# Counts that begin at zero, other norm and start-up steps, and other slots in the delta stage of a two-layer kernel

## The chip, the cores and the metric

The kernel runs on all 8 cores of one Trainium2 chip, each core the same program. The metric is device time in microseconds of the slowest core. TensorE (PE in rows) does matrix products, VectorE (DVE) and GpSimd (POOL) elementwise work, ScalarE (ACT) activations by tables, and SyncE (SP) issues the transfers.

## What is computed

Four sublayers with residual sums over x of 4 x 512 x 256. In short, from the reference:

```python
x = x + _L0_attn_ref(_layernorm(x), ...)   # gated memory: conv, silu, l2 norms, associative scan
x = x + _L0_ffn_ref(_layernorm(x), ...)    # causal attention, then 16 experts, top 4, shared expert
x = x + _L1_attn_ref(_layernorm(x), ...)   # gated delta rule, 16 heads of 128
x = x + _L1_ffn_ref(_layernorm(x), ...)    # silu(gate) * up, down
```

The third holds most of the time. With q, k, v from projections, a short convolution and silu, and the decay g from two products and a softplus, each head runs

```python
S = S * ge_t[..., None]
kv = einsum('bhk,bhkv->bhv', k_t, S)
upd = (v_t - kv) * b_t[..., None]
S = S + einsum('bhk,bhkv->bhkv', k_t, upd)
o_t = einsum('bhk,bhkv->bhv', q_t, S) * scale
# then o * rsqrt(mean(o*o) + EPS) * o_norm_w * silu(gate_o), and the product with Wo
```

## The kernel before

One program goes through stages: ln0, memory, ln1, attention, rms2, experts, ln2, delta, ln3 and ffn. A stage is a block in which each engine has its own instruction list, written out by hand; engines meet only through semaphores.

**Counts.** A `Tally` (L117 on) is a semaphore with a step per turn. `at(turn, n)` gives the value to wait for. So that waits on turns before the first are met, `prime` (L130) raises each semaphore by four turns' worth; every engine primes the semaphores it gives at the start of a stage, one instruction each. The memory stage has 20 on ScalarE, 15 on VectorE, 14 on TensorE and 1 on GpSimd; attention 6, 5, 5 and 4; experts 5, 3, 3 and 2; delta 23, 16, 13 and 10; the last ffn 2, 1, 3 and 0.

**Norm stages** (`norm_stage`, L152). TensorE multiplies with the mean matrix (L202), VectorE centres (L241), ScalarE squares (L217), TensorE takes the mean of the squares (L208), ScalarE loads the table of logarithm and exponential (L219) and makes the scale (L222, L224), VectorE applies it (L249). TensorE has fill matmuls (`fill`, L149), products of a spare tile with itself that nobody reads: four before the first variance product, one after it and fourteen after the second. rms2 has no centring.

**Start.** SP issues X, the constant matrices, small and vec (L2162 to L2165); ScalarE waits for all four and copies from the matrices into the spare tile (L2174).

**The delta stage** (L1480 to L2102) works on pairs of heads in ten turns. In each turn three parts are interleaved: A projects and prepares a pair (A runs in turns 0 to 7), B builds the chunks' triangular inverses for the pair before (turns 1 to 8), C runs the recurrence over chunks and the output of the pair before that (turns 2 to 9). Turns 2 to 7 have all three and are called steady. A turn has steps s, and in a step the parts come in sub-steps k = 0, 1, 2; `turns` (L1427) walks through them in an order that each engine gives as a string, and work that can be placed freely sits in tables of slots (s, k): LIN (projections on TensorE, L1513), TAKE (their results out of the banks on ScalarE, L1729 and L1732), SILU, SUM (L1518), NORM, SQUARE, TIMES_BETA (GpSimd, L2059), DECAY (ScalarE, L1777), and SPLIT_HIGH and SPLIT_LOW, which make two parts of the next pair's weights (ScalarE L1683, GpSimd L2031).

Part B's chain in a step is: product at L1544/L1548, turn-over at L1556, ScalarE's copy ts (L1789), product zl (L1574), ScalarE's copies z (L1802), product tl (L1583), VectorE's update of tm (L1974). Part C's chain for a chunk is rl (L1624), VectorE's r (L1990), ul (L1634), ScalarE's u (L1830), sl (L1643), VectorE's state (L2001), and for output chunks the products L1650 and L1651. At its end stand o, its norm (L1841 to L1847, L2011), the gate's silu (L1820), GpSimd's product with the gate (L2100) and the output product wl (L1666).

Of the kernel before, what the change touches and what calls it, by code (L numbers as in the profile page):

```python
# [28 lines left out]
F32 = mybir.dt.float32  # L29
# [7 lines left out]
P = 128  # L37
B, T, C = 4, 512, 256
# [78 lines left out]
AHEAD = 4  # L117


class Tally:  # L120
# [31 lines left out]
def norm_stage(nc, name, K, src, dst, centred, eps_col, weight_col=None, first=0, mask_padding=False, parts=None, then=None, fills=(4, 1, 14)):  # L152
# [8 lines left out]
    with ExitStack() as ctx:  # L161
# [33 lines left out]

        @block.tensor
# [71 lines left out]
def memory_stage(nc, K, X, XN, w, w_in):  # L268
# [3 lines left out]
    with ExitStack() as ctx:  # L272
# [51 lines left out]
        def _(pe):  # L324
            for x in pe_gives:
                x.prime(pe)
# [55 lines left out]
        def _(act):  # L382
            for x in act_gives:
                x.prime(act)
# [51 lines left out]
        def _(pool):  # L436
            for x in pool_gives:
                x.prime(pool)
# [7 lines left out]
        def _(dve):  # L446
            for x in dve_gives + [conv_step]:
                x.prime(dve)
# [73 lines left out]
def attention_stage(nc, K, HID, XN, parts):  # L522
# [4 lines left out]
    with ExitStack() as ctx:  # L527
# [44 lines left out]
        def _(pe):  # L572
            for x in (lin, scored, turned, pv_done, o_lin):
                x.prime(pe)
# [100 lines left out]
        def _(act):  # L675
            for x in (got, expd, o_high, qk_high, v_high, wo_high):
                x.prime(act)
# [88 lines left out]
        def _(pool):  # L766
            for x in (normed, qk_low, v_low, wo_low):
                x.prime(pool)
# [47 lines left out]
        def _(dve):  # L816
            for x in (maxed, inverted, spread, added, o_low):
                x.prime(dve)
# [83 lines left out]
def swiglu_stage(nc, name, K, X, XN, weights, first):  # L902
# [7 lines left out]
    with ExitStack() as ctx:  # L910
# [16 lines left out]
        def _(pe):  # L927
            for x in (gate_lin, up_lin, used):
                x.prime(pe)
# [27 lines left out]
        def _(act):  # L957
            for x in (silud, up_got):
                x.prime(act)
# [8 lines left out]
        def _(dve):  # L968
            made.prime(dve)
# [10 lines left out]
def experts_stage(nc, K, X, XN, weights, HID, parts):  # L980
# [14 lines left out]
    with ExitStack() as ctx:  # L995
# [56 lines left out]
        def _(pe):  # L1052
            for x in (gate_lin, up_lin, used):
                x.prime(pe)
# [44 lines left out]
        def _(act):  # L1099
            for x in (silud, up_got, up_high, down_high, hid_high):  # L1100
                x.prime(act)
# [54 lines left out]
        def _(pool):  # L1156
            for x in (up_low, down_low):
                x.prime(pool)
# [29 lines left out]
        def _(dve):  # L1188
            for x in (made, weighed, hid_low):
                x.prime(dve)  # L1190
# [95 lines left out]
def delta_stage(nc, K, X, XN, parts, W, dram):  # L1286
# [25 lines left out]
    LIN = ((0, 0), (0, 1), (0, 2), (1, 0), (1, 1), (2, 0), (2, 1), (3, 0), (3, 1), (4, 2), (5, 1), (6, 0), (6, 2), (7, 0), (7, 2), (8, 1))  # L1312

    TAKE = ((0, 0), (0, 1), (0, 2), (1, 0), (1, 2), (2, 1), (3, 0), (3, 1), (4, 2), (5, 0), (5, 1), (6, 2), (7, 0), (7, 1), (8, 0), (8, 1))
# [12 lines left out]


    SPLIT_HIGH = {(2, 0): D_G, (6, 0): D_K, (7, 1): D_V, (7, 2): D_Q, (8, 2): D_F2}
    SPLIT_LOW_POOL = {(3, 0): D_G, (8, 0): D_Q, (8, 1): D_F2}  # L1330
    SPLIT_LOW_DVE = {(8, 0): D_V, (8, 1): D_K}
    FREE_AFTER = {D_Q: K0, D_K: V0, D_V: G0, D_F2: QS0, D_G: GT0 + PB}
    with ExitStack() as ctx:
# [141 lines left out]
        def _(pe):  # L1475
            for x in given["pe"]:
                x.prime(pe)
# [113 lines left out]
            def Cp(i, s, k):  # L1591
# [18 lines left out]
                if 0 <= ci < NC_:  # L1610
# [7 lines left out]
                    if k == 0 and ci > 0:  # L1618
# [7 lines left out]
                        spare(i, 1)  # L1626
                    if k == 1:
# [9 lines left out]
                        spare(i, 1)  # L1637
                    if k == 2:
                        pe.wait_ge(*c_u.at(i, ci + 1))
                        if ci < NC_ - 1:  # L1640
# [4 lines left out]
                            if ci < OC0:  # L1645
                                spare(i, 1)
# [686 lines left out]
```

## Time and profile before

| | us |
|---|---|
| time, median of 3 runs (953.02 to 954.21) | 953.48 |
| the profiled execution, its own time | 956.53 |
| its span on the slowest core, core 4 | 954.8 |
| spans of the other cores | 942.0 to 951.0 |
| TensorE busy on core 4 | 865.4 (91%) |
| VectorE busy | 612.8 (64%) |
| ScalarE busy | 573.1 (60%) |
| GpSimd busy | 516.5 (54%) |

The mean granted clock of TensorE is 0.962 on core 4 and 0.968 to 0.980 on the others. On core 4 the memory stage begins with TensorE at 22.16, the delta stage at 412.06, its steady turns run from 501.4 to 843.3 in turns of about 57.0, turn 8 to 891.8, turn 9 to 920, and the last ffn ends the span. Busy shares are means over stages with different limits, so what an edit is worth has to be read where it lies. In the rows below an idle time in brackets is that of the engine ahead of the row, with what ended it.

### The profile page before, as it was taken

What the parts mean: (1) busy time and instruction counts of PE and PEld (TensorE: products, weight loads), DVE (VectorE), ACT (ScalarE), POOL (GpSimd) and SP (SyncE); (2) the same over time, 40 slices, a digit from 0 to 9 for tenths busy, and PEclk for the clock granted to TensorE, in tenths of its full rate; (3) what the DMA queues carried; (4) which work ended last, traced back from release to release, by engine and by line L of the source; (5) the groups of instructions that cost most, each with busy time, mean ns of one, the idle gap of its engine ahead of it and who ended that gap; (6) DMA issues with size and microseconds to landing.
All of it is one profiled execution on the core that took longest, in us unless ns stands there. A gap on an engine that the chain in (4) does not pass through costs nothing. (4 is left out here: it accounts for less than half of the span.)

```text
span 954.8 us, 16434 instructions; the slowest of 8 cores (942.0 to 954.8 us)
## 1 busy us (share of the span) xinstructions
PE 865.4 (91%) x4941; PEld 698.0 (73%) x4941; DVE 612.8 (64%) x1291; ACT 573.1 (60%) x1277; POOL 516.5 (54%) x754
## 2 busy tenths in 40 slices
PE   5976999999969999966899999999999999989878
PEld 3425777777747888743778888888888888879656
DVE  2643555555535988476879787887978888755221
ACT  2755555555536666467585866768686685845332
POOL 0012555555304766223978787787877778786100
PEclk9977999999988999997999999999999999999899
DMA  5201245121003322043100101010010100000000
GB/s 147 74 1 72 86 180 194 48 62 47 1 0 104 94 66 61 1 119 118 40 14 23 53 23 63 23 31 33 24 62 24 63 5 30 2 12 1 1 0 12
DMA packets 20134, 48.07 MB, mean 50 GB/s; under 512 B 4656, under 2 KB 7856, under 8 KB 19152
## 3 DMA queue, kind: packets, MB, share of 16 engines
q1 hardware_dynamic: 20048, 47.02, 15.5%
q8 instruction: 42, 0.69, 0.3%
q14 instruction: 44, 0.36, 0.1%
HBM read 46.68 MB, written 0.33 MB: 49 GB/s over the span
## 5 line engine op out<-in xcount | busy, mean ns | idle before, releaser
L2088 POOL TENSOR_TENSOR dl_kq<-dl_kq,dl_dec 128x256 f32<-128x256 f32 x112 | 81.6, 729 | 71.8 <-PE dl_k L1548 71.8
L1548 PE MATMUL dl_k<-dl_kq,dl_ks 128*128 128x128 f32 (+1 forms) x896 | 110.6, 275 | 2.9 <-POOL dl_ks L2091 2.0
L1548 PEld LDWEIGHTS dl_k<-dl_kq,dl_ks 128*128 128x128 f32 x896 | 106.4, 192 | 4.8 <-issue 2.7
L1513 PE MATMUL dl_a<-XN_part,dl_w_part 128*128 128x512 f32 (+2 forms) x384 | 83.7, 356 | 8.0 <-DVE dl_yq L1895 5.1
L804 POOL TENSOR_TENSOR att_prob<-att_prob,att_inv 128x128 f32<-128x128 f32 (+1 forms) x64 | 45.5, 720 | 66.6 <-DVE att_inv L833 66.6
L2091 POOL TENSOR_TENSOR dl_ks<-dl_ks,dl_dec 128x256 f32<-128x256 f32 x112 | 80.7, 721 | 0.0
L1802 ACT ACTIVATE dl_z<-dl_t 64x128 f32<-64x128 f32 x192 | 52.0, 271 | 36.3 <-PE dl_t L1574 32.7
L1513 PEld LDWEIGHTS dl_a<-XN_part,dl_w_part 128*128 128x128 f32 x384 | 59.3, 192 | 18.1 <-DVE dl_yq L1895 7.1
L1974 DVE TENSOR_TENSOR dl_tm<-dl_tm,dl_t 128x256 f32<-128x256 f32 x112 | 46.0, 415 | 38.0 <-PE dl_t L1583 36.4
L1166 POOL TENSOR_TENSOR moe_up_part<-moe_up,moe_up_part 128x512 fp32r<-128x512 f32 x25 | 35.9, 1440 | 57.1 <-ACT moe_up_part L1108 57.1
L1574 PEld LDWEIGHTS dl_t<-dl_tm,dl_mt 128*128 128x128 f32 x384 | 47.4, 190 | 21.0 <-issue 14.1
L1574 PE MATMUL dl_t<-dl_tm,dl_mt 128*128 128x128 f32 x384 | 53.6, 282 | 9.1 <-ACT dl_ts L1789 8.5
L592 PE MATMUL att_lin<-XN_part,att_qk_part 128*128 128x512 f32 x192 | 53.2, 416 | 6.5 <-POOL att_qk_part L784 6.5
L827 DVE CUSTOM_DVE_ANT_0 att_s<-att_s,causal 128x128 f32<-128x128 f32 (+1 forms) x64 | 31.8, 497 | 42.3 <-PE att_s L610 40.9
L1583 PEld LDWEIGHTS dl_t<-dl_z,dl_ts 128*128 128x128 f32 x384 | 49.7, 190 | 10.1 <-ACT dl_z L1802 6.1
L1583 PE MATMUL dl_t<-dl_z,dl_ts 128*128 128x128 f32 x384 | 56.1, 286 | 0.6 <-ACT dl_z L1802 0.6
L2089 POOL TENSOR_TENSOR dl_kq<-dl_kq,dl_dec 128x128 f32<-128x128 f32 x112 | 53.7, 480 | 0.0
L1789 ACT ACTIVATE dl_ts<-dl_t 128x256 f32<-128x256 f32 x96 | 31.7, 378 | 32.7 <-PE dl_t L1556 32.6
L592 PEld LDWEIGHTS att_lin<-XN_part,att_qk_part 128*128 128x128 f32 x192 | 36.5, 197 | 14.5 <-ACT att_qk_part L695 6.9
L728 ACT ACTIVATE att_prob<-att_s,att_negmax 128x128 f32<-128x128 f32 (+1 forms) x64 | 33.8, 528 | 22.1 <-PE att_t L619 16.0
L1953 DVE TENSOR_TENSOR dl_mt<-dl_k,dl_level_mask 128x256 f32<-128x256 f32 x96 | 40.4, 421 | 9.4 <-PE dl_k L1548 8.7
L852 DVE TENSOR_TENSOR HID<-HID,att_o_ps 128x512 f32<-128x512 f32 x32 | 22.0, 689 | 34.1 <-PE att_o_ps L640 34.1
(275 smaller groups left out, 2336.8 us busy)
## 6 DMA issues: line engine op xcount, KB each, us to landing
dw_proj<-in_delta_w SPq DMA_DIRECT2D x8, 1152.0 KB, 5.6
att_w<-in_attn_w SPq DMA_DIRECT2D x16, 512.0 KB, 4.5
moe_up<-in_ff_up SPq DMA_DIRECT2D x5, 1024.0 KB, 6.8
dl_beta<-beta_rows SPq DMA_DIRECT2D x16, 256.0 KB, 3.4
moe_down<-in_ff_down SPq DMA_DIRECT2D x5, 512.0 KB, 7.6
dw_out<-in_delta_w SPq DMA_DIRECT2D x8, 256.0 KB, 5.3
moe_share<-route_rows SPq DMA_DIRECT2D x8, 256.0 KB, 3.5
moe_up<-in_ff_up SPq DMA_DIRECT2D x1, 1280.0 KB, 7.6
```

The source lines that it names most:

```text
L592: mm = nc.tensor.matmul(out[:], weight, parts[x][:, c, :], start=w + x + c == 0, stop=(w, x) == PARTS[-1] and c == KC - 1)
L804: nc.gpsimd.tensor_tensor(part, part, inv[:, u % 2, i:i + 1].broadcast_to([P, (i + 1) * P]), ALU.mult).then_inc(normed.sem, 1)
L1513: mm = nc.tensor.matmul(out[:, 0:width], w_parts[w][:, b, (KC * m + c) * P:(KC * m + c + 1) * P], rhs(x, c), start=n == 0, stop=n == len(p ...
L1548: mm = nc.tensor.matmul(bank_k[b][:, c * CH:c * CH + reads * HALF], ks[p][:, at], second, start=True, stop=True)
L1574: mm = nc.tensor.matmul(bank_t[b][:, q * CH:(q + 1) * CH], seconds, firsts[:, q * per:(q + 1) * per], start=True, stop=True)
L1583: mm = nc.tensor.matmul(bank_t[b][:, q * CH:(q + 1) * CH], ts[:, b, q, :], both, start=True, stop=True)
L1802: nc.scalar.activation(chunks(z, b)[rows].rearrange("p (q two) h -> p q two h", two=2)[:, :, half, :], own, ACT.Copy, scale=-1.0).then_inc ...
L1953: nc.vector.tensor_tensor(part, both[:, :, 0], bcast(mask, 1, NC_), ALU.mult).then_inc(b_m.sem, 1)
L1974: nc.vector.tensor_tensor(part, part, got, ALU.add if l else ALU.subtract).then_inc(b_tm.sem, 1)
L2088: nc.gpsimd.tensor_tensor(halves_of(keys, 1), halves_of(keys, 1), bcast(d[:, :, 0], 2, half), ALU.mult).then_inc(b_kd.sem, 1)
L2089: nc.gpsimd.tensor_tensor(halves_of(queries, 1), halves_of(queries, 1), bcast(d[:, nb // 2:, 0], 2, half), ALU.mult).then_inc(b_qd.sem, 1)
L2091: nc.gpsimd.tensor_tensor(first, first, bcast(d[:, :, 1], 2, half), ALU.mult).then_inc(b_ks.sem, 1)
```

## The change

It has five parts.

1. `prime` is gone; `at` gives the count from zero, and zero where it would be negative.
2. `norm_stage` has 1, 0 and 12 fills in place of 4, 1 and 14, and loads the table ahead of the squares. SP can wait for transfers in it.
3. At the start the matrices come in three transfers, the mean matrix first; X, the mean matrix and small are waited for, the others in ln0; the spare tile is set by VectorE.
4. In the delta stage most free work has other slots, and the order strings of ScalarE, VectorE and GpSimd differ.
5. For the last pair the gate's silus run one turn sooner with a table load of their own, the gate is multiplied into o on GpSimd before the norm, and turn 9 has two fills where it had one.

Cut to its core:

```diff
-    def prime(self, eng):
-        eng.sem_inc(self.sem, AHEAD * self.per)
...
-        return self.sem, (AHEAD + turn) * self.per + (self.per if n is None else n)
+        return self.sem, max(0, turn * self.per + (self.per if n is None else n))
...
-def norm_stage(..., fills=(4, 1, 14)):
+def norm_stage(..., fills=(1, 0, 12), loading=None):
...
+            nc.scalar.preload_act_table_set(LN_EXP)
             for t in range(NT):
                 if centred:
                     act.wait_ge(centre_ready, t + 1)
                 nc.scalar.activation(squares[:, :, tok(t)], body[:, :, tok(t)], ACT.Square).then_inc(square_ready, 1)
-            nc.scalar.preload_act_table_set(LN_EXP)
...
-    LIN = ((0, 0), (0, 1), (0, 2), (1, 0), (1, 1), (2, 0), (2, 1), (3, 0), (3, 1), (4, 2), (5, 1), (6, 0), (6, 2), (7, 0), (7, 2), (8, 1))
+    LIN = ((0, 0), (0, 1), (0, 2), (1, 0), (1, 1), (2, 0), (2, 2), (3, 0), (4, 0), (4, 2), (5, 1), (6, 0), (6, 1), (7, 0), (7, 2), (8, 1))
-    TAKE = (..., (6, 2), (7, 0), (7, 1), (8, 0), (8, 1))
+    TAKE = (..., (6, 1), (7, 0), (7, 1), (8, 1), (8, 2))
-    SILU = ((0, 2), (1, 0), (1, 2), (2, 0), (2, 2), (3, 1))
+    SILU = ((0, 2), (1, 1), (1, 2), (2, 0), (2, 2), (4, 0))
-    DECAY = ((5, 2), (8, 1))
-    LOGS_NEXT = (3, 1)
+    DECAY = ((5, 2), (8, 0))
+    LOGS_NEXT = (4, 0)
+    SILU_LAST = (5, 2)
-    SUM = ((5, 0), (6, 1))
-    NORM_Q, NORM_K = ((7, 2), (8, 0)), ((6, 2), (7, 2))
-    SQUARE = ((1, 0), (2, 0), (3, 0), (3, 2))
-    TIMES_BETA = ((7, 1), (7, 2))
-    SPLIT_HIGH = {(2, 0): D_G, (6, 0): D_K, (7, 1): D_V, (7, 2): D_Q, (8, 2): D_F2}
-    SPLIT_LOW_POOL = {(3, 0): D_G, (8, 0): D_Q, (8, 1): D_F2}
-    SPLIT_LOW_DVE = {(8, 0): D_V, (8, 1): D_K}
+    SUM = ((4, 2), (6, 1))
+    NORM_Q, NORM_K = ((7, 2), (8, 1)), ((6, 2), (7, 2))
+    SQUARE = ((1, 0), (3, 1), (3, 2), (4, 0))
+    TIMES_BETA = ((7, 0), (7, 1))
+    SPLIT_HIGH = {(2, 2): D_G, (7, 0): D_V, (7, 2): D_K, (8, 0): D_F2, (8, 1): D_Q}
+    SPLIT_LOW_POOL = {(2, 2): D_G, (7, 2): D_Q, (8, 0): D_F2}
+    SPLIT_LOW_DVE = {(8, 0): D_V, (8, 2): D_K}
...
-                        spare(i, 1)
+                        spare(i, 2)
...
+                if i == PAIRS - 2 and (s, k) == SILU_LAST:
+                    silu_gate(i + 1, 0)
+                    silu_gate(i + 1, 1)
+                    nc.scalar.preload_act_table_set(LN_EXP)
...
-            turns("A0 B0 C0 B1 C1 A1 C2 A2 B2", A, Bp, Cp, close=logs_next)
+            turns("A0 B0 C0 B1 C1 A1 C2 B2 A2", A, Bp, Cp, close=logs_next)
-            turns("A0 B0 C0 A1 B1 C1 B2 A2 C2", A, Bp, Cp)
+            turns("A0 B0 C0 C1 A1 B1 B2 C2 A2", A, Bp, Cp)
-            turns("B0 C0 A0 A1 B1 C1 C2 B2 A2", A, Bp, Cp)
+            turns("B0 A0 C0 B1 A1 C1 B2 A2 C2", A, Bp, Cp)
...
-                        sp.dma_start(K.mats[:], dram["mats"][:]).then_inc(loaded, 16)
+                        sp.dma_start(K.mats[:, MEAN_C], dram["mats"][:, MEAN_C]).then_inc(loaded, 16)
                         sp.dma_start(K.small[:], dram["small"][:]).then_inc(loaded, 16)
-                        sp.dma_start(K.vec[:], dram["vec"][:]).then_inc(loaded, 16)
+                        sp.dma_start(K.vec[:], dram["vec"][:]).then_inc(others_in, 16)
+                        sp.dma_start(K.mats[:, EYE], dram["mats"][:, EYE]).then_inc(others_in, 16)
+                        sp.dma_start(K.mats[:, MEAN_C + 1:], dram["mats"][:, MEAN_C + 1:]).then_inc(others_in, 16)
...
-                        sp.wait_ge(loaded, 64)
-                    def _(act):
-                        act.wait_ge(loaded, 64)
-                        nc.scalar.activation(K.spare[:], K.mats[:, 0:T // P, :].rearrange("p m n -> p (m n)"), ACT.Copy).then_inc(spare_made, 1)
+                        sp.wait_ge(loaded, 48)
```

## Rows read from the trace of the kernel before

**Rows 1.** Windows of core 4: us; each engine's busy us (instructions); clock; DMA share; GB/s.
```profile
615.60:672.60 57.00, 54.30 (x402) 48.61 (x401) 46.71 (x103) 40.97 (x98) 44.73 (x72) 1.00 0.11 36
898.00:908.50 10.50, 9.96 (x35) 7.42 (x36) 1.45 (x4) 2.05 (x3) 0.00 (x0) 0.52 0.01 2
```

**Rows 2.** Timeline of the start: begins at, us, engine, line, operation, count.
```profile
1.66 0.43 SPq L2164 DMA_DIRECT2D small<-in_small  x1
...
6.99 0.63 ACT L2174 ACTIVATE spare<-mats 128x512 fp32r<-128x512 f32 x1 [4.97 <-DMA vec<-in_vec]
```

**Rows 3.** Transfer issues of the first 30 us: count, size, median us to landing.
```profile
small<-in_small SPq DMA_DIRECT2D x1, 3.5 KB, 3.7
```

**Rows 4.** Timeline of ln0, TensorE.
```profile
11.33 2.27 PE L149 MATMUL ln_psf<-spare 128*128 128x512 f32 x4
...
13.39 1.47 PE L208 MATMUL ln_psv<-ln_squares,mats 128*128 128x256 f32 x4
...
15.60 3.53 PE L149 MATMUL ln_psf<-spare 128*128 128x512 f32 x14
```

**Rows 5.** Timeline where the memory stage and the delta stage open.
```profile
19.97 0.33 SPq L2151 DMA_DIRECT2D causal<-in_causal  x1
...
21.41 0.69 DVE L459 TENSOR_REDUCE mem_w_sum<-memory_w 128x32 f32<-128x512 f32 x1 [3.76 <-issue]
...
22.16 6.54 PE L313 MATMUL mem_p<-XN,memory_w 128*128 128x512 f32 x8 [3.02 <-issue]
...
409.89 0.35 SPq L1444 DMA_DIRECT2D dl_level_mask<-in_level_mask  x1
...
412.06 1.88 PE L1480 MATMUL dl_k<-XN,dw_b 128*16 128x512 f32 x4 [2.98 <-issue]
```

**Rows 6.** Timeline of core 7, the same first products of the memory stage.
```profile
22.18 3.67 PE L313 MATMUL mem_p<-XN,memory_w 128*128 128x512 f32 x8 [3.02 <-issue]
```

**Rows 7.** Timeline of ln1 and rms2, ScalarE.
```profile
75.83 1.28 ACT L219 ACT_TABLE_LOAD   x1
...
77.13 0.47 ACT L222 ACTIVATE ln_logvar<-ln_psv,small 128x256 f32<-128x256 f32 x1
...
280.81 0.47 ACT L222 ACTIVATE rms_logvar<-rms_psv,small 128x256 f32<-128x256 f32 x1 [1.25 <-PE rms_psv L208]
```

**Rows 8.** Timelines of one steady turn, late part: ScalarE, TensorE and GpSimd.
```profile
659.18 0.64 ACT L1789 ACTIVATE dl_ts<-dl_t 128x256 f32<-128x256 f32 x2
...
659.69 1.13 PE L1574 MATMUL dl_t<-dl_tm,dl_mt 128*128 128x128 f32 x8 [0.64 <-ACT dl_ts L1789]
...
670.07 1.13 PE L1574 MATMUL dl_t<-dl_tm,dl_mt 128*128 128x128 f32 x8 [0.44 <-ACT dl_ts L1789]
...
670.16 1.67 POOL L2059 TENSOR_TENSOR dl_ks<-dl_kq,dl_beta 128x512 f32<-128x512 f32 x1 [1.82 <-DVE dl_kq L1929]
...
671.79 1.45 POOL L2031 TENSOR_TENSOR dl_w_part<-dw_proj,dl_w_part 128x512 fp32r<-128x512 f32 x1
...
673.77 0.97 PE L1513 MATMUL dl_a<-XN_part,dl_w_part 128*128 128x260 f32 x6
```

**Rows 9.** Timeline of turn 7, TensorE.
```profile
830.42 1.13 PE L1574 MATMUL dl_t<-dl_tm,dl_mt 128*128 128x128 f32 x8
```

**Rows 10.** Timeline of turn 8, ScalarE.
```profile
879.38 0.38 ACT L1789 ACTIVATE dl_ts<-dl_t 128x256 f32<-128x256 f32 x1 [2.07 <-PE dl_t L1556]
```

**Rows 11.** Timeline of turn 9.
```profile
894.24 1.28 ACT L1820 ACT_TABLE_LOAD   x1
...
895.54 0.72 ACT L1820 ACTIVATE dl_gate<-dl_gate_raw 128x256 f32<-128x256 f32 x2
...
896.17 0.36 ACT L1830 ACTIVATE dl_u<-dl_c 128x256 f32<-128x256 f32 x1
...
904.57 1.22 PE L1634 MATMUL dl_c<-dl_r,dl_tt 128*128 128x128 f32 x4
...
910.93 0.71 PE L1634 MATMUL dl_c<-dl_r,dl_tt 128*128 128x128 f32 x4 [0.28 <-DVE dl_r L1990]
...
917.67 0.72 POOL L2100 TENSOR_TENSOR dl_o<-dl_o,dl_gate 128x256 f32<-128x256 f32 x1 [0.43 <-DVE dl_o L2011]
```

More of the change, by code:

```diff
@@ L114, in __exit__ @@
         self.nc.all_engine_barrier()
-AHEAD = 4
 class Tally:
@@ L149, in fill, with norm_stage @@
         nc.tensor.matmul(out, K.spare[:, 0:P], K.spare[:], start=True, stop=True)
-def norm_stage(nc, name, K, src, dst, centred, eps_col, weight_col=None, first=0, mask_padding=False, parts=None, then=None, fills=(4, 1, 14)):
+def norm_stage(nc, name, K, src, dst, centred, eps_col, weight_col=None, first=0, mask_padding=False, parts=None, then=None, fills=(1, 0, 12), loading=None):
     NT = 2
@@ L194, in tok, with _ @@
             return slice(first + t * TILE, first + (t + 1) * TILE)
+        @block.sync
+        def _(sp):
+            if loading is not None:
+                sp.wait_ge(*loading)
         @block.tensor
@@ L436, in _ @@
         def _(pool):
-            for x in pool_gives:
-                x.prime(pool)
             for m in TURNS:
@@ L572, in _ @@
         def _(pe):
-            for x in (lin, scored, turned, pv_done, o_lin):
-                x.prime(pe)
             def unit(u, first=False, more=True):
@@ L1636, in Cp @@
                         mm.then_inc(c_ul.sem, 1)
-                        spare(i, 1)
+                        spare(i, 2)
                     if k == 2:
@@ L1645, in Cp @@
                             if ci < OC0:
-                                spare(i, 1)
+                                spare(i, 2)
                         if ci >= OC0:
@@ L1673, in _ @@
         def _(act):
-            for x in given["act"]:
-                x.prime(act)
             def split(pair, m):
@@ L1779, in logs_next @@
             def logs_next(i, s, k):
-                if (s, k) == LOGS_NEXT:
+                if (s, k) == LOGS_NEXT and i <= PAIRS:
                     nc.scalar.preload_act_table_set(LN_EXP)
@@ L1803, in Bp, with silu_gate @@
                                                  ACT.Copy, scale=-1.0).then_inc(b_zed.sem, 1)
+            def silu_gate(i, b):
+                act.wait_ge(*a_took.at(i, GT0 + b + 1))
+                act.wait_ge(*c_gate.at(i - 1, b + 1))
+                nc.scalar.activation(gate[:, b, :], gate_raw[i % 2][:, b, :], ACT.Silu).then_inc(c_gs.sem, 1)
             def Cp(i, s, k):
@@ L1816, in Cp @@
                         nc.scalar.activation(chunks(tt, b).rearrange("p g n -> p (g n)"), bank_t[b][:], ACT.Copy).then_inc(c_tt.sem, 1)
[L1817 to L1820 removed]
+                if s == 1 and k < PB and i < PAIRS - 1:
+                    silu_gate(i, k)
+                if i == PAIRS - 2 and (s, k) == SILU_LAST:
+                    silu_gate(i + 1, 0)
+                    silu_gate(i + 1, 1)
+                    nc.scalar.preload_act_table_set(LN_EXP)
                 if 0 <= ci < NC_ and k == 1:
@@ L1849, in _ @@
             act.wait_ge(cleared, len(CLEAR))
-            turns("A0 B0 C0 B1 C1 A1 C2 A2 B2", A, Bp, Cp, close=logs_next)
+            turns("A0 B0 C0 B1 C1 A1 C2 B2 A2", A, Bp, Cp, close=logs_next)
         @block.vector
         def _(dve):
-            for x in given["dve"]:
-                x.prime(dve)
             for buf in CLEAR:
@@ L2010, in Cp @@
                     dve.wait_ge(*c_rs.at(i, b + 1))
-                    nc.vector.scalar_tensor_tensor(o[:, b, :], o[:, b, :], w_on, onorm[:, b, :], ALU.mult, ALU.mult).then_inc(c_nrm.sem, 1)
+                    if i == PAIRS - 1:
+                        dve.wait_ge(*c_gate.at(i, b + 1))
+                        dve.wait_ge(*c_sq.at(i, b + 1))
+                    nc.vector.scalar_tensor_tensor(o[:, b, :], (o if i < PAIRS - 1 else gate)[:, b, :], w_on, onorm[:, b, :], ALU.mult, ALU.mult).then_inc(c_nrm.sem, 1)
                 if s == NC_ + 3 and k < KC:
@@ L2016, in Cp @@
                     nc.vector.tensor_tensor(X[:, m, HALF_T:T], X[:, m, HALF_T:T], bank_c[m][:, 0:HALF_T], ALU.add).then_inc(c_add.sem, 1)
-            turns("A0 B0 C0 A1 B1 C1 B2 A2 C2", A, Bp, Cp)
+            turns("A0 B0 C0 C1 A1 B1 B2 C2 A2", A, Bp, Cp)
         @block.gpsimd
         def _(pool):
-            for x in given["pool"]:
-                x.prime(pool)
             def split(pair, m):
```

49 lines of the change are left out of this document (10 added, 39 removed).

## The prediction

> **What bounds the kernel now.** I read the windows first. In a steady turn of the delta stage TensorE is busy 54.30 of 57.00 us, VectorE 46.71, GpSimd 44.73 and ScalarE 40.97, all at a granted clock of 1.00 [rows 1]. So a turn is a chain of TensorE's work with some 2.7 us of holes, and an edit that only moves work on another engine pays where that work closes such a hole. Six of these turns make a third of the span. Then I read the timeline wherever a stage opens, since there TensorE is not the bound: the start waits for four transfers and a copy [rows 2, 3], a norm stage waits for ScalarE's table or for fill matmuls [rows 4, 7], and a stage's own work starts well after its first issue [rows 5]. Last I read the end of the delta stage, where only the recurrence of the last pair is left and each small step lies on the path [rows 11]. The profiled execution took 956.53 us, 3.05 above the median of 953.48. Its slowest core carries two pieces of half clock that others don't: eight matmuls that open the memory stage take 6.54 us there and 3.67 on core 7 [rows 5, 6], and a window of turn 9 shows a clock of 0.52 [rows 1].
>
> **The sum, part by part** (us gained on the profiled execution).
>
> *Start, 2.2.* ScalarE's copy into the spare tile begins at 6.99, released by the vec transfer, and takes 0.63 [rows 2]. After the change, X, the mean matrix and small are waited for. small is issued at 1.66 and lands 3.7 later [rows 2, 3], at 5.4; that is 1.6 earlier. The copy is gone: VectorE fills the tile while the loads run. 1.6 + 0.6 = 2.2. Bounds: 0.6 if the smaller first transfer lands no sooner, 2.3 at most.
>
> *First norm stage, 1.8.* Four fills of 2.27 stand ahead of the variance product, which starts as soon as they end and shows no wait [rows 4]. Three fewer are 3 x 0.57 = 1.7. The fill between the tiles goes too, and two of the fourteen at the end (0.25 each of 3.53 [rows 4]), but only a part of those lies on the path, and some warming is lost: 1.8 in all, from 1.0 to 2.5.
>
> *Counts.* The prime instructions stand ahead of each engine's first work. In the memory stage SP's first issue is at 19.97, VectorE's first instruction at 21.41 (15 primes), TensorE's at 22.16 (14) [rows 5]: 1.44 and 2.19. VectorE's convolution feeds what ends last there, so I take 1.35 (from 1.0 to 2.0). In the delta stage the same two marks are 409.89 and 412.06 [rows 5]: 2.17, of which some 0.15 is the opening itself, so 2.0. Attention, experts and the last ffn have at most six on an engine; 13 on ScalarE at 1.44 / 15 = 0.1 give 1.3, of which 1.0 is taken, as the weight transfers cover a part.
>
> *The other norm stages, 2.8.* In ln1 the table load of 1.28 runs from 75.83 and the logarithm follows at 77.13, with no other wait [rows 7]: moved ahead of the squares it lies in ScalarE's idle time, so 1.3. For ln2 and ln3 I take 1.1 and 0.9, below the load, since the logarithm then waits for the variance product. In rms2 nothing centres ahead of the squares, so the load now delays them; the logarithm there waited 1.25 for the variance product [rows 7], which comes later: -0.5, from 0 to -1.0. 1.3 + 1.1 + 0.9 - 0.5 = 2.8. A rule that bears on this: "What ACT_TABLE_LOAD costs" in "ScalarE: Activation LUTs" of the Trainium skill gives about 1283 ns for the load and 1380 more for a drain at each switch. The first figure is the row's; for the second the row leaves 0.02 us (75.83 + 1.28 to 77.13). By the page each of the three would give up to 2.66.
>
> *Steady turns, 6 x 0.45 = 2.7.* At one point of a turn ScalarE has decay, a weight split and then the copy ts at 659.18, and the product after it starts at 659.69 with 0.64 idle, released by that copy [rows 8]. In turn 7, which has no next weights to split, the same product shows no idle time [rows 9]. The new slots take that split (slot (6,0)) away, so about 0.5 of the 0.64 comes back. At the turn's end the like product waits 0.44 for its copy [rows 8]; there splits and decay trade places and I count nothing. The other moves: the gate projection behind sl1 and the q sum earlier in a slot lose some cover (0.1); the turned value and gate takes, the silus and squares are moved inside time in which VectorE or ScalarE has slack, and VectorE's order within a turn hardly changes. Against it, GpSimd's low part of q comes behind a later split, and the next turn's projection q could wait 0.15 to 0.3. In favour, the same low part begins at 671.79 today, straight after the beta product of 670.16 [rows 8], which now comes a slot sooner. I take 0.45 net, from -0.3 to 1.0.
>
> *Turn 8, -0.8.* The last pair's gate silus with their table move here: 1.28 and 0.72 [rows 11], and a second load of 1.28 brings the logarithm's set back, 3.3 in all. The gap ahead of ScalarE's copy at 879.38 is 2.07 [rows 10], so about 1.2 sticks out, and a part of it is taken up later in the turn: -0.8, from 0 to -1.5. By the skill's price of a switch (above) the two loads would be 5.3 and some 3.2 more would stick out.
>
> *Turn 9, 2.1.* With the silus gone from here, the first u, which waits behind table load and silus and starts at 896.17 [rows 11], can start once its product is out, about 895.1: 1.05. The second gate product on GpSimd, at 917.67 [rows 11], moves ahead of the norm and off the end of the path: 0.72 and two hand-overs, 1.05.
>
> *Clock, 4.8.* Both half-clock pieces follow TensorE idling: 3.02 us ahead of the memory stage's matmuls [rows 5], and single small groups in turn 9. The first gap shrinks by 2, worth up to 6.54 - 3.67 = 2.87; I take 2.5. In turn 9 groups of four matmuls take 1.22 at the low level and 0.71 at the full one [rows 11]; five groups and an output product are 3.3, and the extra fills there make a fall less likely: 2.3 taken.
>
> Sum: 2.2 + 1.8 + 1.35 + 2.0 + 1.0 + 2.8 + 2.7 - 0.8 + 2.1 = 15.15 without the clock. 956.53 - 15.15 - 4.8 = 936.6. From the other side, the median less the sum is 938.3, and it holds a part of the clock's price, some 1.9: again about **936.5 us**.
>
> **Rivals.**
>
> *B, slots and clock give nothing: 941.* The 0.45 per turn closes one hole and opens another, and the clock falls elsewhere; 15.15 - 2.7 = 12.45 off the median. For: each of a turn's holes has another last releaser.
>
> *C, the slots close more: 924.5.* Eight of a turn's holes, 4.2 us counting the stretched matmuls, wait for VectorE or ScalarE; half of them closed is 2.1 in seven turns, 14.7 against 2.7. Against: only one hole [rows 8] has its cause removed visibly.
>
> *E, fewer fills leave TensorE cold: 947.* With two or three fewer fills ahead, the matmuls that open a stage run at the lower level, as those at 22.16 do (2.87 on core 4 [rows 5, 6]); in three stages 8.6, and the clock's gain of 2 is gone: 936.5 + 10.6 = 947. Against: the gap that the fills must cover is shorter now. "The HAM clock gate" (Part 1) in "TensorE: Matmul & The Clock Gate" of the Trainium skill speaks for E: the throttled level is the default and activity lifts it. The two cores' rows agree that both levels occur at one place.
>
> *D, the turn's end becomes a GpSimd chain: 959, slower.* The split of q moves behind the last z copies; the low part of q, and behind it f2's, key and the next projection q, which starts at 673.77 [rows 8], would come up to 3.3 later in six turns: 20 us. It decides from 14.3 / 6 = 2.4 us per turn, where it has eaten the rest of the sum. Against: GpSimd is held by the beta product until 671.79 anyhow [rows 8], so 0.7 can bite.
>
> **How the numbers follow.** Chances: forecast 0.55 (its own range 932 to 941), B 0.2, C 0.1, E 0.1, D 0.05. The range 929 to 944.5 takes in B and the bounds of the steady turns (3.3 below and 4.5 above the forecast), the rest of the terms' bounds (some 4 either way), and leaves out E, D and the far half of C. A comparison of this kernel can tell about 0.2%, 1.9 us, from no change. All cases but D lie below that: faster 0.93; a half-way D gives same 0.02; slower 0.05.
>
> **What would show each step.** Start and counts: TensorE's first matmul near 6 us, and each stage's first work 0.2 us after its opening. Norms: the logarithm released by the variance product. Slots: the idle time of the product after ts gone and turns near 56.6 us; D would show GpSimd's low q late and the first projection waiting for it. Turn 8 and 9: u without a table load ahead, a copy ts about 1 us later in turn 8. Clock: no window near 0.5. The prediction fails if steady turns grow, or if the slowest core falls to half clock in a third place.

## The result and the profile after

The changed kernel takes 932.89 us (median), the kernel before 953.85 in the same comparison. That is 21.0 us, where 17.0 were forecast (936.5), and the forecast range of 929 to 944.5 holds it. The ratio is 0.9777, with an interval of 0.9756 to 0.9798, which is 21.3 us. Executions in which a whole die ran at a lower clock, whatever the kernel, are left out of all ratios, while each of these two medians has one among its four. The profiled execution took 931.86 with a span of 930.1 on core 7; the other cores' spans are 926.8 to 929.8. So the cores also lie closer together: the slowest is 1.4 above the mean of the eight, where it was 6.7 above it.

Since the slowest core is another one, the stages are compared by the mean over the eight cores, from marks in each core's trace (the first matmul or last addition of a stage). Means add up, and the columns do.

| stretch | before | after | difference | forecast, without clock |
|---|---|---|---|---|
| start to ln0's first product | 8.17 | 5.73 | -2.44 | -2.2 |
| ln0 and memory | 59.27 | 55.24 | -4.03 | -3.15 |
| ln1 | 16.36 | 15.00 | -1.36 | -1.3 |
| attention | 187.79 | 186.98 | -0.81 | attention, experts and ffn: -1.0 |
| rms2 | 10.71 | 11.46 | +0.75 | +0.5 |
| experts | 110.77 | 109.33 | -1.44 | |
| ln2 and delta's opening | 14.04 | 10.49 | -3.55 | -3.1 |
| delta, turn 0 | 43.04 | 42.55 | -0.49 | 0 |
| turns 1 to 7 | 390.98 | 388.12 | -2.86 | -2.7 |
| turn 8 | 48.14 | 49.53 | +1.39 | +0.8 |
| turn 9 | 25.33 | 21.47 | -3.86 | -2.1 |
| ln3 | 7.87 | 7.09 | -0.78 | -0.9 |
| ffn | 25.58 | 25.66 | +0.08 | |
| sum | 948.06 | 928.65 | -19.41 | -15.15 |

The page of the changed kernel, its first lines, and the group of the product after ts (busy, mean of one, idle ahead of it and its main releaser):

```profile
span 930.1 us, 16245 instructions; the slowest of 8 cores (926.8 to 930.1 us)
PE 850.2 (91%) x4920; PEld 686.7 (74%) x4920; DVE 610.8 (66%) x1292; ACT 571.5 (61%) x1275; POOL 520.3 (56%) x754
L1543 PE MATMUL dl_t<-dl_tm,dl_mt 128*128 128x128 f32 x384 | 54.6, 282 | 4.2 <-ACT dl_ts L1756 3.5
```

The same group of the kernel before:

```profile
L1574 PE MATMUL dl_t<-dl_tm,dl_mt 128*128 128x128 f32 x384 | 53.6, 282 | 9.1 <-ACT dl_ts L1789 8.5
```

So TensorE waits 5.0 us less for ScalarE's ts over the stage (8.5 to 3.5). Timeline of the changed kernel, core 7, at the start and where memory and delta open:

```profile
1.65 0.43 SPq L2137 DMA_DIRECT2D small<-in_small  x1
...
5.25 3.75 PE L201 MATMUL ln_psm<-X,mats 128*128 128x256 f32 x8 [5.25 <-PEq L2132]
...
15.50 0.33 SPq L2124 DMA_DIRECT2D causal<-in_causal  x1
...
15.55 3.67 PE L312 MATMUL mem_p<-XN,memory_w 128*128 128x512 f32 x8 [0.88 <-PEq L114]
15.55 0.69 DVE L450 TENSOR_REDUCE mem_w_sum<-memory_w 128x32 f32<-128x512 f32 x1 [1.96 <-PEq L114]
...
396.43 0.36 SPq L1415 DMA_DIRECT2D dl_level_mask<-in_level_mask  x1
...
396.48 1.45 PE L1449 MATMUL dl_k<-XN,dw_b 128*16 128x512 f32 x3 [1.18 <-PEq L114]
```

These answer to [rows 2, 5]: TensorE and VectorE begin 0.05 after SP's first issue, where they began 2.2 and 1.4 after it. The eight products that open memory take 3.67, as on core 7 before [rows 6]. ScalarE in ln1 and rms2 of the same core, against [rows 7]:

```profile
62.52 1.28 ACT L213 ACT_TABLE_LOAD   x1 [7.40 <-PEq L114]
...
66.27 0.47 ACT L221 ACTIVATE ln_logvar<-ln_psv,small 128x256 f32<-128x256 f32 x1 [0.36 <-PE ln_psv L207]
...
268.07 0.47 ACT L221 ACTIVATE rms_logvar<-rms_psv,small 128x256 f32<-128x256 f32 x1 [1.64 <-PE rms_psv L207]
```

The load lies in idle time and the logarithm is now released by the variance product. A steady turn and a window of turn 9 (windows of core 7: length, busy us of each engine, and third from the end the granted clock):

```profile
604.30:660.80 56.50, 54.40 (x402) 48.81 (x401) 46.33 (x102) 41.34 (x97) 45.39 (x72) 1.00 0.11 36
880.00:890.50 10.50, 9.19 (x53) 6.35 (x52) 2.06 (x6) 2.26 (x6) 0.61 (x1) 1.00 0.00 0
```

Against [rows 1] the window is 0.5 shorter with as much work in it (by the marks of all cores a turn is 0.6 shorter, 57.08 to 56.48), and turn 9 is at the full clock. The products that stood with 0.64 and 0.44 of idle time in [rows 8] have none:

```profile
641.78 1.13 PE L1543 MATMUL dl_t<-dl_tm,dl_mt 128*128 128x128 f32 x8
...
651.94 1.34 PE L1543 MATMUL dl_t<-dl_tm,dl_mt 128*128 128x128 f32 x8
```

These are not the only holes that moved. Over turns 2 to 7, which are 3.2 shorter together, the waits of TensorE were, before (core 4: what waited, its releaser, us in total, times, longest):

```profile
PE dl_t L1574 <- ACT dl_ts L1789: 7.2, 16, 0.6
PE dl_a L1513 <- DVE dl_vc L1897: 3.6, 12, 0.3
PE dl_c L1624 <- DVE dl_state L2001: 1.7, 6, 0.3
```

and after (core 7):

```profile
PE dl_c L1593 <- DVE dl_state L1973: 3.5, 6, 0.6
PE dl_c L1612 <- ACT dl_u L1804: 2.8, 6, 0.5
PE dl_t L1543 <- ACT dl_ts L1756: 1.9, 6, 0.3
```

The waits for ts shrink by 5.3, and those of projections for VectorE's dl_vc by 3.6, to none: 8.9 together. Against that the waits for the state, for u (none before) and for the turn-over (0.2 to 1.3) grow by 5.7. The difference is the 3.2.

Turn 8 and 9 of core 7, ScalarE and TensorE, against [rows 10, 11]:

```profile
857.90 0.72 ACT L1775 ACTIVATE dl_gate<-dl_gate_raw 128x256 f32<-128x256 f32 x2
858.65 1.28 ACT L1794 ACT_TABLE_LOAD   x1
859.94 0.66 ACT L1756 ACTIVATE dl_ts<-dl_t 128x256 f32<-128x256 f32 x2
...
860.47 1.13 PE L1543 MATMUL dl_t<-dl_tm,dl_mt 128*128 128x128 f32 x8 [0.75 <-ACT dl_ts L1756]
...
875.44 0.38 ACT L1804 ACTIVATE dl_u<-dl_c 128x256 f32<-128x256 f32 x1 [0.93 <-PE dl_c L1603]
```

The silus and the second load now hold ts, and TensorE waits 0.75 for it; u comes 0.72 after its product began.

Most of what the table holds beyond the sum is in the clock. The eight products that open memory took 6.54 on core 4, 5.37 on four other cores and 3.67 on three; they now take 3.67 on all eight. Turn 9 had a stretch at the lower level (granted clock 0.5) on seven of the eight cores, and now has none. The experts opened at the lower level on all eight cores, and now do on two (5 and 7). Their first gate and up products, core 4, before:

```profile
289.01 2.91 PE L1059 MATMUL moe_g<-XN_part,moe_up_part 128*128 128x512 f32 x6
291.71 2.68 PE L1059 MATMUL moe_u<-XN_part,moe_up_part 128*128 128x512 f32 x6
```

and after, on the same core:

```profile
276.73 1.64 PE L1035 MATMUL moe_g<-XN_part,moe_up_part 128*128 128x512 f32 x6 [0.18 <-issue]
278.20 1.56 PE L1035 MATMUL moe_u<-XN_part,moe_up_part 128*128 128x512 f32 x6
```

The first 16 us of the stage, windows of core 4 before and then after, show a granted clock of 0.79 and 1.00:

```profile
286.40:302.40 16.00, 15.97 (x62) 12.94 (x63) 9.26 (x13) 9.29 (x17) 7.80 (x7) 0.79 0.38 120
```

```profile
274.60:290.60 16.00, 15.61 (x76) 12.60 (x77) 10.36 (x14) 11.22 (x21) 9.33 (x9) 1.00 0.39 118
```

Twelve products are 2.4 us longer at the lower level (5.59 against 3.20). That is a second price of what stands ahead of an opening: its own time, and then the products behind it. The lower level has not left the place altogether. Windows of core 4, rms2 and the experts' opening before, then rms2 after:

```profile
273.70:280.50 6.80, 5.00 (x12) 3.56 (x12) 0.79 (x2) 2.43 (x3) 0.00 (x0) 0.50 0.00 0
287.30:294.10 6.80, 6.80 (x22) 5.74 (x22) 4.72 (x7) 3.25 (x7) 2.25 (x2) 0.50 0.87 276
```

```profile
264.80:271.50 6.70, 5.47 (x13) 3.96 (x14) 0.98 (x3) 4.20 (x8) 0.00 (x0) 0.50 0.00 0
```

In the changed kernel all eight cores run 6.8 us of rms2 at the lower level, and on six of them the clock then stays up through the experts' opening.

### The profile page after: what moved, and what is told of

Its sections match the earlier page's. It is cut to its first block and busy times, and to the rows that moved or that the text cites. A ratio compares the mean times of both kernels' runs of the same rounds, so it can differ in the third digit from the quotient of the medians.

```text
span 930.1 us, 16245 instructions; the slowest of 8 cores (926.8 to 930.1 us)
## 1 busy us (share of the span) xinstructions
PE 850.2 (91%) x4920; PEld 686.7 (74%) x4920; DVE 610.8 (66%) x1292; ACT 571.5 (61%) x1275; POOL 520.3 (56%) x754
## 5 line engine op out<-in xcount | busy, mean ns | idle before, releaser
L2061 POOL TENSOR_TENSOR dl_kq<-dl_kq,dl_dec 128x256 f32<-128x256 f32 x112 | 84.3, 753 | 56.3 <-PE dl_k L1517 56.3
L2004 POOL TENSOR_TENSOR dl_w_part<-dw_proj,dl_w_part 128x512 fp32r<-128x512 f32 (+1 forms) x24 | 29.7, 1249 | 30.9 <-ACT dl_w_part L1650 30.8
```

The lines of the kernel that those rows point to most:

```text
L2061: nc.gpsimd.tensor_tensor(halves_of(keys, 1), halves_of(keys, 1), bcast(d[:, :, 0], 2, half), ALU.mult).then_inc(b_kd.sem, 1)
```

## Experiments

Times are medians, ratios are against the kernel before on the same chip, and gains in us follow from the ratios. Stages are compared by the means over the cores of one trace of each kernel.

**1. Counts from zero alone.**

```diff
-    def prime(self, eng):
-        eng.sem_inc(self.sem, AHEAD * self.per)
...
-        return self.sem, (AHEAD + turn) * self.per + (self.per if n is None else n)
+        return self.sem, max(0, turn * self.per + (self.per if n is None else n))
```

> The kernel before with part 1 alone, counts from zero. By my sum: memory 1.35, delta's opening 2.0, attention, experts and last ffn 1.0, so 4.35 less: 949.1. The profile of the whole change shows some 4 us more than my sum, in the attention stage (188.5 to 186.9 from its first product to its last addition), the experts (111.2 to 108.6) and between ln2 and delta. If these come with the counts, because TensorE idles less ahead of a stage, this kernel shows them too and takes 945 to 946. If they come with the norm stages, attention and experts stay within 0.5 of what they were and the time is 949.

Measured: 944.4, ratio 0.9895 (0.9873 to 0.9916): 10.0 us, more than twice the term. By the mean of the cores ln0 and memory are 2.0 shorter (term 1.35); ln1, attention, rms2 and experts together 2.65 (term 1.0, with the ffn); ln2, delta's opening and its turn 0 3.3 (term 2.0). Another 1.0, net, lies in stretches that the counts don't touch, mostly turns 8 and 9. Memory's eight opening products take 3.67 on all eight cores here. The experts of core 4 open at the full clock (window of their first 16 us):

```profile
277.70:293.70 16.00, 15.59 (x76) 12.61 (x77) 10.33 (x14) 11.22 (x21) 9.32 (x9) 1.00 0.38 118
```

Core 0 shows the same; on the other six cores the first six products of the experts still take 2.90, as before. So most of the missing gain comes with the counts, and largely in the stages that my sum priced lowest.

**2. Norm stages alone.**

```diff
-... fills=(4, 1, 14)):
+... fills=(1, 0, 12), loading=None):
...
+            nc.scalar.preload_act_table_set(LN_EXP)
             for t in range(NT):
                 if centred:
...
-            nc.scalar.preload_act_table_set(LN_EXP)
```

> The kernel before with part 2 alone: fills of 1, 0 and 12 and the table load ahead of the squares. By my sum: ln0 1.8, ln1 1.3, ln2 1.1, ln3 0.9, rms2 -0.5, so 4.6 less: 948.9. If the missing 4 us come with the norm stages, attention and experts are shorter by 1.6 and 2.6 here and the time is 945. If fewer fills leave TensorE cold (rival E), the first products of memory, attention or experts take up to 2.9 longer and the time is 952 or more.

Measured: 949.02, ratio 0.995 (0.9929 to 0.9971), 4.8 us; the term was 4.6. ln0 1.15 (to the memory stage's first product), ln1 0.95, ln2 0.7 and ln3 0.4 shorter by the mean, rms2 1.0 longer, so the direct part is 2.2, less than half of the term; the rest of memory (1.05), attention (1.1) and experts (0.6) are shorter as well, which makes up for it. Of rival E only delta's turn 0 shows anything, 0.8 longer; memory, attention and experts went the other way. Timeline of this kernel, ln1 of core 7, ScalarE: the load ahead and the logarithm released by its product, as in the whole change:

```profile
66.58 1.28 ACT L219 ACT_TABLE_LOAD   x1 [7.57 <-PEq L114]
...
70.33 0.47 ACT L227 ACTIVATE ln_logvar<-ln_psv,small 128x256 f32<-128x256 f32 x1 [0.36 <-PE ln_psv L213]
```

**3. Slots and orders alone.**

```diff
-    SPLIT_HIGH = {(2, 0): D_G, (6, 0): D_K, (7, 1): D_V, (7, 2): D_Q, (8, 2): D_F2}
+    SPLIT_HIGH = {(2, 2): D_G, (7, 0): D_V, (7, 2): D_K, (8, 0): D_F2, (8, 1): D_Q}
...
```

The other slot tables and the three order strings are those of the change.

> The kernel before with part 4 alone, slots and order strings. By my sum 0.45 in each of six turns, 2.7 less: 950.8, with the idle time of the product after ts near 0.1 where it was 0.64. The profile of the whole change has steady turns of 56.48 where they were 57.08, so 0.6 in five turns, and turn 1 0.3 longer: 2.9 less if that is all from the slots. By rival B, that the turns are shorter for another reason, no change: 953.5.

Measured: 951.24, ratio 0.9964 (0.995 to 0.9978), 3.4 us. Turns 1 to 7 are 2.75 shorter by the mean (390.98 to 388.23), as in the whole change (2.86). The group of the product after ts on this kernel's page:

```profile
L1575 PE MATMUL dl_t<-dl_tm,dl_mt 128*128 128x128 f32 x384 | 54.5, 282 | 3.5 <-ACT dl_ts L1790 2.7
```

9.1 of idle time became 3.5, and the waits of turns 2 to 7 are those of the whole change: 1.9 for ts, 2.8 for u, 3.5 for the state. So the shorter turns come with the slots and orders, and rival B, by which they are shorter for another reason, falls. Which slot closes or opens which hole was not separated. Turn 9, which this part leaves alone, takes 23.6 on all eight cores here, 1.7 less by the mean: it has no lower stretch.

**4. The last pair alone.**

```diff
+                if i == PAIRS - 2 and (s, k) == SILU_LAST:
+                    silu_gate(i + 1, 0)
+                    silu_gate(i + 1, 1)
+                    nc.scalar.preload_act_table_set(LN_EXP)
...
-                        spare(i, 1)
+                        spare(i, 2)
...
```

The gate product ahead of the norm belongs to it, as in the change.

> The kernel before with part 5 alone, the last pair. By my sum turn 9 2.1 shorter and turn 8 0.8 longer, so 1.3 less without the clock: 952.2, and up to 2.3 more on a core whose turn 9 fell to half clock: 949.9. If the two extra table loads of turn 8 cost their whole length, turn 8 is 3.3 longer and the time is 954.5 or more. If the second fills do nothing for the clock, some core still shows a granted clock near 0.5 in turn 9.

Measured: 951.8, ratio 0.9968 (0.9953 to 0.9983), 3.1 us. Turn 9 takes 21.5 on all eight cores; before, cores without a low clock took 23.6 and the others 24.6 to 26.9. So the direct gain is 2.1, as worked out, and the rest is clock: core 4 before had 10.5 us at 0.52 in this turn [rows 1], and here a window over the turn (core 7, the slowest) shows 1.00. Since turn 9 is at the full clock in experiment 3 as well, the second fills are not shown to be what keeps it there. The window:

```profile
894.00:918.00 24.00, 20.63 (x111) 14.64 (x112) 5.61 (x15) 6.09 (x15) 1.41 (x2) 1.00 0.00 1
```

Turn 8 is longer by 1.0 on cores of like clock (48.4 to 49.4, 46.8 to 47.8), by the wait that this kernel's timeline shows, first ScalarE's rows and then TensorE's (core 7):

```profile
877.85 1.28 ACT L1828 ACT_TABLE_LOAD   x1
879.15 0.66 ACT L1790 ACTIVATE dl_ts<-dl_t 128x256 f32<-128x256 f32 x2
```

```profile
879.67 1.13 PE L1575 MATMUL dl_t<-dl_tm,dl_mt 128*128 128x128 f32 x8 [0.75 <-ACT dl_ts L1790]
```

**5. The start alone, twice.**

```diff
-                        sp.dma_start(K.mats[:], dram["mats"][:]).then_inc(loaded, 16)
+                        sp.dma_start(K.mats[:, MEAN_C], dram["mats"][:, MEAN_C]).then_inc(loaded, 16)
...
-                        sp.wait_ge(loaded, 64)
+                        sp.wait_ge(loaded, 48)
...
```

The spare tile set by VectorE and the semaphore of the other transfers belong to it.

> The kernel before with part 3 alone, the start. By my sum 2.2 less: 951.3, with TensorE's first matmul near 6 us where it was near 8. If the smaller transfers land no sooner, 0.6 less. The four other parts alone summed to about 21 us already, which is what the whole change gave; so if the parts are independent this one should show nothing, and if it shows 2.2 then the parts overlap by that much.

> Part 3 alone once more, since two cores of the first run stood at half clock for 100 us inside the attention stage. By my sum 2.2 less than the kernel before, 951.3. The six undisturbed cores of that run start the first norm stage 2.1 sooner and the attention stage 2.3 sooner, but end at 944.6 to 948.8, a median hardly under that of before; if what is gained at the start is given back by TensorE's clock in later stages, the time is 953.5.

Measured: 968.99 the first time, beside 967.69 for the kernel before. In its trace cores 6 and 7 need 13 us more than the others in the attention stage, so this time says nothing of the start. The second time one execution can be compared, 951.4. That fits 2.2 and is too little for an interval. The traces agree on the step: the first product comes at 5.88 and 5.63 by the mean, where it came at 8.17, for example in the timeline of the second run, core 4:

```profile
5.81 3.75 PE L207 MATMUL ln_psm<-X,mats 128*128 128x256 f32 x8 [5.81 <-PEq L2164]
```

In that trace the cores' spans are 1.2 shorter by the mean, with the first product 2.5 sooner; whether a part is given back later stays open with one execution of each. With 2.2 for this part the five parts alone sum to 23.5 by their ratios, where the whole gave 21; by the mean spans of their traces they sum to 18.1, where the whole gave 19.4. So they add up to within some 2.5 us.

**6. The change with the fills of before.**

```diff
-... fills=(1, 0, 12), loading=None):
+... fills=(4, 1, 14), loading=None):
```

> The changed kernel with the fills of before, 4, 1 and 14 in each norm stage. If fewer fills shorten the norm stages, as my sum says, ln0 is 1.7 longer, the others up to 0.5 each, and the time is 932.9 plus 2 to 3.5, 935 to 936.4. If fills warm TensorE for the stage that follows (rival E), attention and experts get shorter instead, by up to 3.8 and 1, and the time is at or below 932.9.

Measured: 936.94, ratio 0.9825 (0.9797 to 0.9854), so about 4 slower than the change, whose interval this one just touches. ln0 is 1.0 longer by the mean, ln2 with delta's opening 1.7, the experts 1.1. rms2 itself is 0.4 shorter, and then the experts of core 4 open at the lower level again, in the timeline and in the window of the first 16 us:

```profile
274.60 2.47 PE L1061 MATMUL moe_w<-gate_w,XN 128*128 128x16 f32 x16 [0.89 <-PEq L114]
276.90 2.91 PE L1035 MATMUL moe_g<-XN_part,moe_up_part 128*128 128x512 f32 x6
```

```profile
274.60:290.60 16.00, 16.00 (x63) 13.03 (x64) 9.36 (x13) 9.36 (x17) 7.77 (x7) 0.79 0.47 118
```

The first six gate products take 2.27 to 2.91 on seven cores and 1.64 on one; in the change six cores take 1.64. More fills ahead of the experts did not give them a faster opening; rival E has the sign wrong here.

**7. The counts' time put back in two stages of the change.**

```diff
         def _(act):
+            for _ in range(6):
+                act.sem_inc(held_act, 1)
...
```

Shown is ScalarE in attention; TensorE has 5 there, GpSimd 4 and VectorE 5, and in the experts TensorE has 3, ScalarE 5, GpSimd 2 and VectorE 3.

> The changed kernel with as many semaphore increments ahead of the attention's and the experts' work on each engine as the primes of before, on semaphores that nobody waits for: the change undone in these two stages as to time, not as to counts. My sum priced both stages' counts, with the last ffn's, at 1.0, so 933.7. The first experiment says that counts were worth 10 and not 4.35; if the 4 to 5 us that I missed are TensorE falling to half clock where it idles a little longer at an opening, the attention stage is back at up to 188.5 from 186.9 and the experts at up to 111.2 from 108.6, with a longer stretch of low clock in each, and the time is 935 to 937.5.

Measured: one execution can be compared, the profiled one, 938.22; there is no interval. Its two slowest cores, 6 and 7, stand at the lower level for 22 us of the last ffn (28.7 there, where the others and the change take 25.6), which this edit does not touch; the other cores end 3.4 above the slowest of the change at most. So the stages are read, and not the time. By the mean of the cores, the way to attention's first product is 0.43 longer and the way to the experts' 0.52: 0.95, which is what my sum paid. But attention itself is 0.52 longer (three cores 188.5 to 188.6, five 186.7 to 187.0), the experts 0.71, and ln2 with delta's opening 0.54: 1.8 more, behind the added instructions. In a second trace of the changed kernel itself (experiment 9) these three lie within 0.11 of the first, while ln0 with memory and turn 8 differ by 0.5 and 0.6. Core 4, the first 16 us of the experts and their first products:

```profile
276.90:292.90 16.00, 15.84 (x70) 12.50 (x71) 8.81 (x13) 9.82 (x19) 8.86 (x8) 0.89 0.41 118
```

```profile
278.82 2.23 PE L1047 MATMUL moe_g<-XN_part,moe_up_part 128*128 128x512 f32 x6
280.85 2.55 PE L1047 MATMUL moe_u<-XN_part,moe_up_part 128*128 128x512 f32 x6
```

This is the nearest to a proof of the second price: half a microsecond of increments ahead of the stage, and its first twelve products take 4.78 in place of 3.20 on core 4. They take 4.6 to 4.8 on six cores and 3.2 on two; in the change it was two and six. One execution and eight cores carry it, no more.

**8. Two edits on top of the change.**

```diff
-            nc.scalar.preload_act_table_set(LN_EXP)
+            if centred:
+                nc.scalar.preload_act_table_set(LN_EXP)
...
+            if not centred:
+                nc.scalar.preload_act_table_set(LN_EXP)
...
-    SILU_LAST = (5, 2)
+    SILU_LAST = (1, 1)
...
-                    nc.scalar.preload_act_table_set(LN_EXP)
...
```

The load of rms2, which is not centred, stands behind its squares; the last pair's silus are done in place in the raw gate, where GpSimd's product reads them.

> The changed kernel with two edits: in rms2 the table load stands behind the squares again, and the last pair's gate silus run in turn 8 right behind those of the pair before, in place in the raw gate, so that they need no table load of their own. By the traces: rms2's logarithm some 0.5 sooner, and the 0.9 that turn 8's product after ts waits is gone; 1.4 less than the changed kernel, 931.5. If the silus at their new place delay the first u of turn 8, half of the 0.9 is given back. If the shorter rms2 changes TensorE's clock in the experts, up to 2.7 either way on top.

Measured: 930.03, ratio 0.9753 (0.9728 to 0.9777), 2.9 less than the change, though the two intervals overlap. rms2 is 1.35 shorter by the mean, not 0.5. On four cores, with as long a lower stretch in it as in the change, it is 0.9 shorter: its first variance product comes sooner too, since the squares no longer stand behind the load. On the other four the lower stretch is half as long and rms2 is 1.8 shorter. Turn 8 has its wait back on the turn-over and not on a table load, and is 1.0 shorter on cores of like clock (50.5 to 49.5, 47.8 to 46.8). ScalarE of core 7:

```profile
854.20 0.39 ACT L1759 ACTIVATE dl_ts<-dl_t 128x256 f32<-128x256 f32 x1 [2.07 <-PE dl_t L1528]
```

**9. More fills in ln1, alone and with the two edits, and the change beside them.**

```diff
-                norm_stage(nc, "ln1", K, X, HID, True, EPS5, parts=parts, then=(XN, EPS6, V_LN1))
+                norm_stage(nc, "ln1", K, X, HID, True, EPS5, parts=parts, then=(XN, EPS6, V_LN1), fills=(1, 0, 24))
```

> The changed kernel with 24 fills in place of 12 after the second variance product of ln1 alone. TensorE idles 5.9 us there between the last fill and the attention's first product, and the first twelve products of that stage take 4.55 us where the next twelve take 3.01. If idling ahead of the stage is what costs the clock, they take 3.0 here and the attention stage is 1.5 shorter, 931.4. If the low clock at the opening has another cause, or 24 fills end after the norm stage's own work, no gain or up to 0.5 more: 932.9 to 933.4.

> The two edits of the third variant of the changed kernel (rms2's table load behind its squares; the last pair's silus behind those of the pair before, in place) together with 24 fills in ln1. If the gains add, 1.4 to 2.9 from the first two and 1.5 from the fills: 928.5 to 930. If the experts' opening falls to half clock because rms2's timing moved, up to 2.7 is lost again: 931 to 932.5.

> The changed kernel itself, on the same chip as its variants. 932.9 as before, within 2 either way by the share of cores whose experts stage opens at half clock.

Measured on one chip: the change 933.66 (ratio 0.9774), with 24 fills 933.89 (0.9794, 0.9749 to 0.9839), with all three edits 930.34 (0.9743, 0.9712 to 0.9775). The fills shorten TensorE's idle time ahead of attention from 5.87 to 3.19 and give the kernel nothing: attention takes 186.96 by the mean, and 187.00 in the change beside it. Timeline of core 7, TensorE, first the change:

```profile
75.73 4.55 PE L581 MATMUL att_lin<-XN_part,att_qk_part 128*128 128x512 f32 x12 [5.87 <-POOL att_qk_part L769]
```

and with 24 fills:

```profile
76.88 4.58 PE L581 MATMUL att_lin<-XN_part,att_qk_part 128*128 128x512 f32 x12 [3.19 <-POOL att_qk_part L769]
```

Core 7 hides what the fills did. By the mean of the cores the first twelve products take 4.48, and 4.86 in the change. There the clock falls 2 to 3.5 us ahead of these products and the lower level holds for 6.8 us; with 24 fills it falls about when they begin and holds for 3.4. Windows of core 7, the change and then 24 fills:

```profile
72.30:79.00 6.70, 3.27 (x8) 2.65 (x9) 0.69 (x1) 2.64 (x9) 4.09 (x6) 0.50 0.47 98
```

```profile
76.90:80.20 3.30, 3.30 (x8) 2.62 (x9) 0.00 (x0) 1.30 (x4) 3.30 (x6) 0.50 0.70 141
```

So the fills halve the lower stretch, but most of what they take away lay in idle time, and the 0.4 us that is left does not reach the end of the stage. The two edits of experiment 8 carry the whole gain, some 3 us under the change: with all three edits the executions take 929.26 to 930.83, the change's 931.87 to 934.01.

## Why the prediction was right, and what was mis-sized

The forecast, 936.5, was the likeliest case and the range holds 932.89; 4 of the 21 us were not forecast.

*Start and turn 9's own part: as worked out.* 2.44 for 2.2, and 2.1 for 2.1 (experiment 4).

*Steady turns: the net gain as forecast, by more holes than forecast.* 2.86 for 2.7 with turn 1, 3.2 in turns 2 to 7. The hole that [rows 8, 9] showed closed, and so did the one at the turn's end and those behind dl_vc, for which I had counted nothing or a small loss; 8.9 closed and 5.7 opened elsewhere. That a sum with one hole came out near is partly luck. Rival B had this right, that a closed hole opens another, and was wrong in that nothing is left; rival C had right that more holes close. Their times, 941 and 924.5, did not come, nor did D: the turns are 0.6 shorter, and in them no projection waits for GpSimd.

*Norm stages: the sum came out, its terms did not.* With part 2 alone ln0 gave 1.15 for 1.8, ln1 0.95 for 1.3, ln2 0.7 for 1.1 and ln3 0.4 for 0.9, and rms2 cost 1.0, clock included, for 0.5: 2.2 for 4.6. The 4.8 of that experiment are made up by stages behind them, which the sum did not foresee, so this is luck. In the table ln1's 1.36 holds 0.4 of counts, which experiment 1 shows, and rms2's 0.75 is what is left after the counts take 0.84 off the same stretch there.

*Counts, priced at 4.35, gave 8.0 in the stages that they open.* The instructions' own time was right where a row carried it (delta's opening 2.17 to 0.05; experiment 7 gives 0.95 for attention and experts). The step that failed is the sentence that gives core 4 two pieces of half clock "that others don't" carry, and the sum that places the clock's gain in these two alone, memory and turn 9. On core 4 both came, 2.87 for 2.5 and 3.2 for 2.3. But five cores opened memory at the lower level and seven had it in turn 9, so the two places gave 1.2 and 1.7 by the mean, and the experts of all cores and parts of attention and delta's opening ran at the lower level too. The sign that I named, no window near 0.5, did not come: rms2 stands at 0.50 for 6.8 us on all eight cores, and the slowest core, 7, has the lower level in the experts' opening; neither is one of the two places.

The granted clock is 0.972 by the mean before and 0.978 after; twice the missing share of the span is 52.8 us at the lower level before and 40.2 after. With 0.43 us lost per us at that level (experts' rows: 2.4 in 5.6), an estimate for the whole kernel is 12.6 x 0.43 = 5.4 us, and rather less, since some of these stretches lie where TensorE is not the limit. I had 4.8 on one core and 1.9 for the median; the table has 4.3 beyond the sum. The rows show low openings behind idle time of TensorE. They show fills shortening one such stretch (experiment 9), and more fills with a slower opening of the experts (experiment 6). "The HAM clock gate" (Part 1) in "TensorE: Matmul & The Clock Gate" of the Trainium skill has the throttled level as the default, lifted by activity. The trace of experiment 9 agrees with that rule, with 6.8 us that became 3.4; rival E, for which the rule spoke, has its sign reversed for the experts in experiment 6.

*rms2 and turn 8 were under-priced.* rms2 cost 0.9 to 1.0 (experiments 8 and 2) for 0.5, at the end of its bounds, and turn 8 cost 1.39 for 0.8 (of which 1.0 is the wait and the rest clock). Both are losses that the change carries, and experiment 8 takes them out.

*Table loads.* The second load begins 0.03 after the silus end, and ts 0.01 after the load ends (858.65 + 1.28 to 859.94). "What ACT_TABLE_LOAD costs" in "ScalarE: Activation LUTs" of the Trainium skill adds 1380 ns of drain to each switch; by that, an estimate, turn 8 would have lost 2 x 1.38 = 2.8 us more (the 3.2 of the prediction was a slip). No row here shows such a drain.

## What to carry to other kernels

Price an instruction ahead of a stage's first work twice: its own time, and the clock of the matmuls behind it, and look at the granted clock of each stage's first microseconds on every core, not on the slowest alone. Take a hole in a saturated engine's stream by its last releaser, move only what stands ahead of that releaser, and then look which waits grew: here 5.7 of 8.9 us came back. A table load belongs in idle time, which is ahead of the squares only where the squares wait for something.

## What was not expected of the hardware

Whether a stage opens at the full clock changed with half a microsecond ahead of it (experiment 7) and with the fills of the norm stage before it (experiment 6), and cores of one execution differ in it: in the changed kernel six cores ran the experts in 108.6 to 109.4 and two in 110.9 and 111.2. It changed in places that an edit did not touch as well: turn 9 has a lower stretch on no core with the slots alone (experiment 3), and on three cores in place of seven with the counts alone (experiment 1). Twelve more fills halved the lower stretch at attention's opening and won no time. What decides where such a stretch falls could not be settled here.
